# Selective-scan stage: diagonal terms added by VectorE in PSUM, with the gates at other places in its order

## The edit

The identity product that added the diagonal terms into the accumulator is gone from TensorE's order. VectorE adds `diag_terms` to the accumulator in PSUM in place, directly ahead of the gate, which reads the sum from there. The gate of the even tile stands at step 13 and no longer 14, that of the odd tile at step 0 of the next pair and no longer 2; both turns of y on TensorE stand one step earlier.

```diff
-            def add_skip(t):
-                pe.wait_ge(s_mul, place_of[t, 0] + 1)
-                pe.wait_ge(s_skip, t + 1)
-                pe.matmul(acc(t), ident, skipped[:, t % 2, :], start=False, stop=True,
-                          skip_group_check=True).then_inc(s_full, 1)
...
                 if p >= 1:
-                    if j == 1:
-                        add_skip(2 * p - 1)
-                    if j == 3:
+                    if j == 2:
                         turn_y(2 * p - 2)
-                    if j == 6:
+                    if j == 5:
                         turn_y(2 * p - 1)
...
-                if j == 13:
-                    add_skip(2 * p)
-            add_skip(TILES - 1)
             turn_y(TILES - 2)
...
             def gate(t):
+
+                dve.wait_ge(s_mul, place_of[t, 0] + 1)
+                dve.wait_ge(s_skip, t + 1)
+                dve.tensor_tensor(acc(t), acc(t), skipped[:, t % 2, :], ALU.add).then_inc(s_full, 1)
                 dve.wait_ge(s_full, t + 1)
...
                 apply_decay(n)
-                if j == 14:
+                if j == 13:
                     gate(2 * p)
                 if n + STEPS < len(products) and not by_pool(n + STEPS):
                     scale(dve, n + STEPS).then_inc(s_scaled, 1)
-                if j == 2 and p >= 1:
+                if j == 0 and p >= 1:
                     gate(2 * p - 1)
```

## What the kernel has to compute

```python
dA = dtr * A
dAc = jnp.cumsum(dA, axis=2)
y_diag = jnp.einsum('bclhn,bcshn,bclsh,bcshp->bclhp', Ch, Bh, Lmat, xdt)
...
y = (y_diag + y_off).reshape(b, s, h, p)
return y + x * D[None, None, :, None]
...
y = y * jax.nn.silu(z)
y = y * jax.lax.rsqrt(jnp.mean(y * y, axis=-1, keepdims=True) + 1e-05) * norm_w
return y @ out_proj_w.T
```

## Where the time went without the edit

| what | value |
|---|---|
| time, median of 3 | 642.42 us (642.24 to 651.47) |
| profiled execution | 643.52 us, span 641.6 us |
| mean granted TensorE clock | 0.924 |
| TensorE matmul busy, whole span | 528.3 us (82%) |
| VectorE busy, whole span | 381.4 us (59%) |
| ScalarE busy, whole span | 263.3 us (41%) |
| GpSimd busy, whole span | 337.9 us (53%) |

### One profiled run, no edit

How to read it: one execution, slowest core, us unless ns; L and a number is a source line. 1 busy time by engine, 2 the same in 40 slices (tenths; PEclk the granted TensorE clock), 3 DMA queues, 4 the chain that set the end, 5 groups by cost and what they waited for, 6 DMA issues and landing times. The chain is left out here.

```text
span 641.6 us, 9276 instructions
## 1 busy us (share of the span) xinstructions
PE 528.3 (82%) x2737; PEld 335.2 (52%) x2737; DVE 381.4 (59%) x976; ACT 263.3 (41%) x605; POOL 337.9 (53%) x318
## 2 busy tenths in 40 slices
PE   1998799889597989990997999666799999999990
PEld 1443344434363666670554777565556666566650
DVE  5895788877357122136586999665844455455441
ACT  2778211201131444400787888501344444344340
POOL 3000997551213667513771999640238787787761
PEclk9999899999988999995797999885599999999996
DMA  7000200000096233240003883013135555454448
GB/s 249 9 1 1 75 0 2 1 0 1 20 256 198 84 93 101 77 147 1 2 1 105 284 271 135 3 57 104 30 106 85 85 85 76 79 85 73 81 61 220
DMA packets 46152, 53.57 MB, mean 83 GB/s; under 512 B 8296, under 2 KB 37752, under 8 KB 46104
## 3 DMA queue, kind: packets, MB, share of 16 engines
q0 software_dynamic: 11232, 18.84, 15.7%
q1 hardware_dynamic: 29576, 30.89, 15.3%
q10 hardware_dynamic: 5296, 3.24, 1.7%
HBM read 37.90 MB, written 15.05 MB: 83 GB/s over the span
## 5 line engine op out<-in xcount | busy, mean ns | idle before, releaser
L1741 POOL DMA_INDIRECT moe_sums_dram<-shared_gate_up,slot_row x47 | 76.3, 1623 | 33.3 <-ACT shared_gate_up L1810 30.8
L2058 PE MATMUL banks<-moe_gate_up,slot_x_turned 128*128 (+1 forms) x188 | 89.4, 598 | 0.0
L1733 POOL DMA_INDIRECT slot_x<-moe_rows_dram,slot_row x47 | 46.5, 989 | 40.8 <-DVE slot_row L1926 26.8
L1955 DVE TENSOR_SCALAR slot_gate<-banks 128x256 f32<-128x256 f32 x47 | 20.0, 425 | 73.4 <-PE banks L2058 73.4
L590 PE MATMUL banks<-scaled_x,g_masked 128*128 128x512 f32 x112 | 57.8, 625 | 6.9 <-DVE banks L715 6.8
L2469 POOL TENSOR_TENSOR w_qkv_raw<-probs,shared_gate_up 128x768 f16<-128x768 f32 x32 | 52.5, 1647 | 9.8 <-ACT shared_gate_up L2486 9.4
L1792 ACT ACTIVATE slot_sigmoid<-slot_gate 128x256 f32<-128x256 f32 x47 | 19.6, 417 | 87.2 <-DVE slot_gate L1955 87.2
L715 DVE TENSOR_TENSOR banks<-banks,target_factors 128x512 f32<-128x512 f32 x60 | 41.5, 692 | 18.9 <-PE banks L590 18.6
L2076 PE MATMUL banks<-moe_down,slot_hidden_turned 128*128 (+1 forms) x188 | 48.4, 380 | 1.4 <-ACT slot_hidden_turned L1798 1.4
L2076 PEld LDWEIGHTS banks<-moe_down,slot_hidden_turned 128*128 128x128 f32 x188 | 35.5, 190 | 25.9 <-issue 23.5
L2058 PEld LDWEIGHTS banks<-moe_gate_up,slot_x_turned 128*128 128x128 f32 x188 | 35.6, 192 | 25.3 <-issue 23.2
(11 more groups left out here) (332 smaller groups left out, 1326.4 us busy)
## 6 DMA issues: line engine op xcount, KB each, us to landing
moe_gate_up<-moe_gate_up_dram SPq DMA_DIRECT2D x16, 512.0 KB, 4.0
moe_down<-moe_down_dram SPq DMA_DIRECT2D x16, 256.0 KB, 5.1
moe_gate_up<-moe_gate_up_dram SPq DMA_DIRECT2D x11, 256.0 KB
moe_rows_dram<-normed_x SPq DMA_DIRECT2D x2, 1024.0 KB, 5.0
moe_down<-moe_down_dram SPq DMA_DIRECT2D x8, 176.0 KB
w_in_raw<-w_in_dram SPq DMA_DIRECT2D x2, 672.0 KB, 6.4
moe_sums_dram<-zero_rows SPq DMA_DIRECT2D x1, 1152.0 KB
residual<-x_dram SPq DMA_DIRECT2D x4, 256.0 KB, 4.4
```

The source lines that it names most:

```text
L1733: pool.indirect_dma_start(xg[:, j % 6, :], None, rows, bass.IndirectOffsetOnAxis(ap=slot_row[:, j:j + 1], axis=0)).then_inc(s_xg[j % 6], 16)
L1741: pool.indirect_dma_start(sums_dram[j % 2], bass.IndirectOffsetOnAxis(ap=slot_row[:, j:j + 1], axis=0), y[:, j % 4, :], None, compute_op=A ...
L2058: m = pe.matmul(out.rearrange("p (c f) -> p c f", f=P), xgt[:, j % 3, k, :], w_gu[:, bass.ds(4 * e, 4), k, :], start=False, stop=k == KT - 1)
```

## Expected

It took TensorE and VectorE, waiting for each other in the scan, as the bound. Gains of 0.3 to 0.6 us at three pair boundaries and some 0.6 us at the end made about 2 us: 642.4 - 2 = 640.4 us, range 637.0 to 643.5.

## Timing with the edit

Change in run time: +0.63%.

| | before | changed |
|---|---|---|
| median | 642.74 us (20 runs) | 646.36 us (20 runs) |
| lowest to highest | 640.05 to 651.47 us | 643.02 to 650.89 us |
| ratio | 1 | 1.0063, 95% interval 1.0042 to 1.0083 |
| profiled execution | 643.52 us, clock 0.924 | 649.57 us, clock 0.917 |

The change costs 3.6 us. The forecast was 640.4 us, range 637.0 to 643.5. The profiled execution of the changed kernel is 3 us above its own median, so its trace shows the mechanisms, and the sizes are taken from medians and from several traces.

What follows compares the result with a forecast made beforehand.

Steps and rivals of the forecast that it cites:

- The sum is about 2 us: Whole scan: gains of 0.3 to 0.6 us at three pair boundaries and some 0.6 us at the end, giving 640.4 us.
- A gain of 0.3 to 0.6 us at each pair boundary: At the scan's three pair boundaries: net gain of 0.3 to 0.6 us each, after the add and gate are paid back.
- The even tile's add and gate hide in VectorE's idle time: Before a pair's last decay: about 1.3 us of add and gate fit into VectorE's 1.30 us idle time.
- The odd tile's add and gate at the head of the next pair are paid back: Before decay 1: about 1.3 us added, repaid by the moved gate (0.6), VectorE's wait (0.53) and TensorE's dropped identity product.
- 0.6 us gained at the end of the scan: Last tile: its gate no longer waits for the identity product and two gates in a row, gaining some 0.6 us.
- The forecast's way to a slower result: Boundary to mid-pair: both engines wait for VectorE, eight times 0.6 us lost less TensorE's return, about 645 us; no separate chance.

## Afterwards

### Why the prediction was wrong

The main cause of the loss is TensorE's clock, and not the time of VectorE's adds. At the scan's end, and in the router products of the next stage (32 narrow products that score the experts), TensorE ran at 1.2 GHz and not at 2.4. What shows it: seven TensorE products that nobody reads were put into its pauses there, three ahead of the last turn (transpose) of y and four behind the last projection, with nothing of VectorE touched. The changed kernel, 1.0063 times the kernel before in 20 runs (interval 1.0042 to 1.0083; 647.7 us and 1.0059 in a second set), then took 643.9 us (ratio 1.0003, interval 0.9972 to 1.0033), and its trace has the full clock from 162 to 182 us. In the kernel before, the same seven gained nothing that could be measured (ratio 0.9984, interval 0.9957 to 1.0011).

The single executions agree. Over 106 of the kernel before and 32 of the changed one, a straight line through time and mean granted clock gives 0.45 us for each 0.001 of clock, and at an equal clock the changed kernel is 0.75 us slower (0.8 us to either side). So about 2.8 of the 3.6 us go with the clock. This is a correlation; the seven products are the test.

What in the change brings the falls on is shown only in part. Without the identity product TensorE stood idle 2.74 us ahead of the last turn, before 1.68, and the projection behind it ran at half rate. But the slow router products also came when the order alone was changed and the identity products stayed (646.4 us, ratio 1.0049).

Point by point:

- **"The sum is about 2 us" of gain, from rows at full clock.** This is the step that failed. The sum had terms for VectorE's and TensorE's work only and none for the clock, which it thus took as fixed; the windows of the kernel before that it used read 1.00. The clock's mean over the runs fell from 0.924 to 0.918. Reckoned as time at half rate, that is 2 x 0.076 x 643.4 = 98 us before and 2 x 0.082 x 647.7 = 106 us after (the traces have 95 and 98 us, and 99 and 107 us), 8 us more, which can cost up to 4 us; measured were 3.6 us in 20 runs and 4.4 us in the second set. The Trainium skill, "TensorE: Matmul & The Clock Gate", section "HAM oscillation — how this bites in real kernels", says that waits between groups of products bring the throttle back, so that the next group starts cold; its example has waits for DMA of about 3 to 5 us. The trace agrees in kind, with a shorter wait amid little work: 2.74 us of idle ahead of the last turn, then 3.36 us for a projection of 1.89.
- **A gain of 0.3 to 0.6 us at each pair boundary.** Missed in size and sign. From the last decay of the first pair to that of the last pair the kernel before took 70.39 and 70.47 us in two traces, the changed one 70.90 us in the trace without a fall of the clock inside that stretch: 0.5 us longer (71.90 us in the other trace, with a fall). The order alone, with the identity products kept, took 69.72 us. So by these traces the moves did gain 0.7 us, and the adds on VectorE took 1.2 us back.
- **The even tile's add and gate hide in VectorE's idle time.** Right: from the even tile's last decay to the pair's last decay it took 1.91 us, before 1.98.
- **The odd tile's add and gate at the head of the next pair are paid back.** Only half right. The next pair's second decay came 1 us late and the fourth was on time again, but `diag_coef` behind it (VectorE's coefficients for the next diagonal terms) grew from 0.29 to 0.90 us, as it now ran beside GpSimd's mask product, and the fifth decay was 0.5 us late. This came at two of the three boundaries. The row fits the Trainium skill, "SBUF — State Buffer", section "Who interferes with whom": a VectorE instruction with two SBUF inputs contends with a GpSimd instruction that reads SBUF. No run moved the mask product alone, so this part is read from the trace and not tried. With the gates moved and the identity products kept it took 0.89 us too, and with the adds on VectorE at the old places 0.29, so its growth belongs to the order and not to the add.
- **0.6 us gained at the end of the scan.** The mechanism was right and the size nearly: the last gate starts 3.37 us after the even tile's last decay, before 3.81, so 0.44 us. It was lost at once: the projection at half rate took 1.5 us more (1.25 in the second trace).
- **The forecast's way to a slower result,** 645 us by VectorE's decays each coming later by the whole add, named a time not far off but the wrong cause: at full clock the change cost a net 0.5 us in the scan, and filling TensorE alone took the loss away. That the time came near is luck.

Where the loss lies, by two traces of each kernel:

| stretch | before | changed |
|---|---|---|
| last decay of the scan to TensorE's first weight load of the next stage | 12.5, 12.5 us | 13.5, 13.4 us |
| from there to the router's result on VectorE | 7.2, 7.3 us | 9.5, 9.2 us |
| the 32 router matmuls in it | 3.8, 3.9 us | 6.8, 6.8 us |

With the 0.5 us of the scan this gives 0.5 + 0.9 + 2.1 = 3.5 us, against 3.6 measured. The match is not proof: one of the two traced executions of the changed kernel had these losses and yet took 643.08 us, the quickest of its set of twelve, in part because its router of the second layer ran in 3.99 us, where the kernel before took 6.85. The stages behind vary by as much as the loss. The router matmuls here are 8 columns wide. In the kernel before, the clock is back at full rate 0.4 us into them, and they take 3.8 us (the first row below is at half rate, the second at full rate):

```profile
174.90:178.20 3.30, 3.30 (x19) 3.30 (x17) 0.75 (x2) 0.66 (x2) 1.48 (x11) 0.50 0.83 250
178.30:181.60 3.30, 3.30 (x32) 3.30 (x31) 2.12 (x16) 0.43 (x1) 0.00 (x0) 1.00 1.06 277
```

The changed one entered them at half rate, and its clock stayed at 0.50 through them:

```profile
176.00:180.00 4.00, 2.07 (x14) 2.10 (x15) 1.43 (x3) 0.60 (x1) 2.37 (x13) 0.86 0.30 103
180.00:184.00 4.00, 4.00 (x22) 4.00 (x20) 2.27 (x16) 0.60 (x1) 0.02 (x1) 0.50 1.01 262
184.00:188.00 4.00, 4.00 (x17) 3.67 (x18) 0.49 (x3) 0.00 (x0) 0.00 (x0) 0.50 1.08 283
```

In both kernels TensorE stands idle 3.6 us ahead of the 16 transposes that feed the router, and the clock falls near their start. In the kernel before it fell 0.2 us after they began (0.4 us ahead of that in a second trace) and was back for the router. In the changed kernel it fell 0.9 and 1.3 us after they began, in the one with the order alone 0.8 us, and then stayed down for 13.7 us, through the router and beyond. With the seven products it did not fall there at all.

What stays open: why the fall comes at one place or the other. The kernel with the order alone had a shorter scan and the same scan end as the kernel before, and still lost 3.1 us. With a VectorE multiply of 0.7 us added behind its scan, it took 647.65 us, and in its trace the clock fell 1.9 us ahead of the transposes and stayed down for 17 us, so no simple rule of the place comes out. The same multiply behind the scan of the kernel before raised the time by 2.7 us (ratio 1.0038, interval 1.0007 to 1.0070, which also holds the bare 0.7 us). So the clock's falls seem to depend also on how the stages' pauses lie in time, and not on TensorE's idle time in the scan alone: the changed kernel with eight products that nobody reads, at the old places of the identity products, still took 646.15 us. No run put in the three or the four of the seven products alone, so the shares of the two pauses are not known. Most kernels have one trace, and the half-rate stretches inside the scan came in some traces of a kernel and not in others.

### What to carry to other kernels

Taking an instruction off TensorE where it is not what the others wait for can cost time: look at TensorE's busy time in the quiet stretches (ends of stages, the head of the next one) before and after, and at what runs right behind them. Here 32 narrow matmuls turned one fall of the clock into 3 us, and a few products that nobody reads were cheaper than the pause. For differences under 1%, compare the mean granted clock over all runs and several traces before blaming the instruction that was moved, and run the unchanged kernel as a control.

### What the runs showed of the hardware that was not expected

- Thirty-two matmuls of 8 columns kept TensorE busy without a gap (4.00 of 4 us) and its clock nevertheless stayed at 0.50 from 180 to 188 us. Entered at full rate, they took 3.7 to 3.9 us, at half rate 6.8 us.
- TensorE work without use, put into its pauses, cost nothing that could be measured: some 6.3 us more of it (2.74 and 3.60 us by their rows) left the kernel before at 643.99 us beside 643.97 (ratio 0.9984, interval 0.9957 to 1.0011).
- VectorE's `diag_coef`, 64 elements wide, took 0.28 to 0.29 us alone and 0.90 us where GpSimd's mask product ran beside it (two inputs in SBUF on either side).
